# A new start for a kernel of sample-wise mixed 3x3 convolutions

## What was changed

- For the first two images, the mixing on VectorE is left out. TensorE computes the mixed and turned kernels at once, by float32 matmuls of the padded kernels with a selector, a scaled 0/1 matrix that holds the image's exponentials. One call of mix_kernels has 24 matmuls, for one of the two convolutions; there are four calls. ScalarE and VectorE apply the softmax's divisor as they read the sums.
- Of the bank's transposes, those of the second convolution run behind the first call, and six of the eight copies are ScalarE's. The statistics of the first image come ahead of them on VectorE. The small rows and the second set of kernels are loaded from ScalarE's queue.
- The warm-up matmuls are left out. The first three images' conv1 takes two passes (with the high image part, then with the low one), and their normalising and crossing is done in halves.
- The hidden groups rotate through four buffers in place of two; the two new ones reuse the space of the kernels as loaded.
- The orders of all engines up to the third image are written out anew.

```diff
-LAPS = 2
-EARLY = 2
-WARM = 7
+MIXED = 2
+EARLY = 3
 PARTS = 4
...
+        spare = natural[:, :, :, :].rearrange("p a b c -> p (a b c)")
+        hid = [h[:, :, :] for h in hid] + [spare[:, i * SPG * W:(i + 1) * SPG * W].rearrange("p (j w) -> p j w", w=W)
+                                           for i in range(2)]
...
+        def kernels_ps(n):
+            return pg[n] if n < 4 else pg[n - 3]
...
+            def cross1_early(t, part, h):
...
+                for half in range(2):
+                    sp.dma_start(halves(c1[t.parity])[half][:, part, half + b0:half + b1, :].rearrange("p b w -> p (b w)"),
+                                 halves(a1[t.parity])[half][:, part, b0:b1, :].rearrange("p b w -> p (b w)")
+                                 ).then_inc(done, 16)
...
-                    pe.wait_ge(wt_act if n % 2 == 0 else wt_dve, (n - 4) // 2 + 1)
+                    pe.wait_ge(wt_act, n - 2)
...
-            def warm_up():
-                pe.wait_ge(whi_ok, 1)
-                for _ in range(WARM):
-                    nc.tensor.matmul(pset[:, P:2 * P], ident[:, :], same[:, :], start=True, stop=True)
+            def mix_kernels(t, v):
+                k = early_set(t, v)
+                pe.wait_ge(padded_ok[v], 1)
+                pe.wait_ge(selector_ok, t.number + 1)
+                if k == 1:
+                    pe.wait_ge(table_ok, 1)
+                else:
+                    pe.wait_ge(w_early, k - 1)
+                for j in range(6):
+                    kw, row = divmod(j, 2)
+                    for eg in range(2):
+                        for h in range(2):
+                            h0 = 1 - row + 2 * h
+                            last = nc.tensor.matmul(
+                                pset[h * P // 2:(h + 1) * P // 2, j * C:(j + 1) * C],
+                                padded[:, v, eg, kw, h0:h0 + 2, :].rearrange("p h c -> p (h c)"),
+                                selector[t.number][:, eg, :], start=eg == 0, stop=eg == 1)
+                last.then_inc(mixed_ps, 1)
...
+            def early_conv1(s, g, part):
+                if part == HI:
+                    if g == 0:
+                        if s.at_least(MIXED):
+                            pe.wait_ge(w_crossed[s.ring], 32 * crossings(s))
+                        else:
+                            pe.wait_ge(w_early, early_set(s, 0))
+                        pe.wait_ge(crossed1_high[s.ring][0], 32)
+                    elif g == 2:
+                        pe.wait_ge(crossed1_high[s.ring][1], 32)
+                    if s.at_least(2):
+                        pe.wait_ge(fin_ok, (s.number - 2) * GRP + g + 1)
+                    elif s.known(1):
+                        pe.wait_ge(hid_ok, g + 1)
+                    elif g in (2, 4):
+                        pe.wait_ge(wt_dve, g // 2)
                     else:
+                        pe.wait_ge(wt_act, (1, 5, 0, 6)[g])
+                    products(0, s, g, PRODUCTS[:2], *conv1_sides(s, g))
+                else:
+                    if g == 0:
+                        pe.wait_ge(lo_half, s.number + 1)
+                        pe.wait_ge(crossed1_low[s.ring], 32)
+                    elif g == 2:
                         wait_low_part(s)
                     products(0, s, g, PRODUCTS[2:], *conv1_sides(s, g)).then_inc(conv1_ps, 1)
...
-            for n in range(8):
+            first, second, third, fourth, fifth = (Sample(i) for i in range(5))
+            for n in range(4):
                 transpose_kernels(n)
-            gather_rows(Sample(0, 0))
+            gather_rows(first)
             transpose_table()
-            logits(Sample(0, 0))
-            gather_rows(Sample(0, 1))
-            logits(Sample(0, 1))
-            warm_up()
-            first_conv1()
-            conv1_group(Sample(0, 1), 0)
-            gather_rows(Sample(0, 2))
-            conv1_group(Sample(0, 1), 1)
-            conv1_group(Sample(0, 1), 2)
-            conv1_group(Sample(0, 1), 3)
-            logits(Sample(0, 2))
+            logits(first)
+            mix_kernels(first, 0)
+            for n in range(4, 8):
+                transpose_kernels(n)
+            early_conv1(first, 0, HI)
+            gather_rows(second)
+            early_conv1(first, 1, HI)
+            early_conv1(first, 2, HI)
+            logits(second)
+            early_conv1(first, 3, HI)
+            early_conv1(first, 4, HI)
+            mix_kernels(second, 0)
+            for g in range(GRP):
+                early_conv1(first, g, LO)
+            early_conv1(second, 0, HI)
+            gather_rows(third)
+            early_conv1(second, 1, HI)
+            mix_kernels(first, 1)
+            early_conv1(second, 2, HI)
+            logits(third)
+            early_conv1(second, 3, HI)
+            early_conv1(second, 4, HI)
+            for g in range(GRP):
+                early_conv1(second, g, LO)
+            mix_kernels(second, 1)
+            for g in range(GRP):
+                conv2_group(first, g)
+            early_conv1(third, 0, HI)
...
+            def weights_high_early(t, v):
+                act.wait_ge(scale_ok, t.number + 1)
+                act.wait_ge(mixed_ps, early_set(t, v))
+                nc.scalar.activation(wts[t.number % WSETS][STRAIGHT][:, v, HI, :], pset[:, 0:TAPS], ACT.Identity,
+                                     scale=col[t.ring][:, RSUM:RSUM + 1]).then_inc(w_early_hi, 1)
...
-                if not (s.known(0) and g < 2):
-                    act.wait_ge(lo2_ok, s.number * GRP + g - 1)
+                if s.number * GRP + g >= len(hid):
+                    act.wait_ge(lo2_ok, s.number * GRP + g + 1 - len(hid))
...
-            load_kernels()
-            for n in range(0, 8, 2):
-                copy_kernels(n)
-            act.wait_ge(coef_ok, 1)
-            act.wait_ge(pads_ok, 1)
-            high_rows(Sample(0, 0), 0, NB // 2)
-            exponentials(Sample(0, 0))
-            high_rows(Sample(0, 0), NB // 2, NB).then_inc(hi1_ok, 1)
-            normalise(Sample(0, 0))
-            weights_high(Sample(0, 0))
-            exponentials(Sample(0, 1))
-            high_part(Sample(0, 1))
-            normalise(Sample(0, 1))
-            weights_high(Sample(0, 1))
+            first, second, third, fourth, fifth = (Sample(i) for i in range(5))
+            load_kernels(0)
+            load_rows()
+            copy_kernels(0)
+            load_kernels(1)
+            copy_kernels(1)
+            copy_kernels(2)
+            copy_kernels(3)
+            wait_high(first)
+            high_rows(first, 0, NB // 4)
+            exponentials(first)
+            high_rows(first, NB // 4, NB // 2).then_inc(hi_half, 1)
+            high_early(first, 1)
+            normalise_early(first, 0)
+            weights_high_early(first, 0)
+            copy_kernels(4)
+            normalise_early(first, 1)
+            copy_kernels(6)
+            high_early(second, 0)
+            exponentials(second)
+            high_early(second, 1)
+            normalise_early(second, 0)
+            normalise_early(second, 1)
+            weights_high_early(second, 0)
+            for g in range(GRP):
+                hidden(first, g)
+            weights_high_early(first, 1)
+            exponentials(third)
+            cross2(first, 0)
+            cross2(first, 1)
+            hidden(second, 0)
+            hidden(second, 1)
+            high_early(third, 0)
+            high_early(third, 1)
+            hidden(second, 2)
+            weights_high(third)
+            hidden(second, 3)
+            hidden(second, 4)
+            weights_high_early(second, 1)
+            normalise_early(third, 0)
...
+            def shares(t):
+                c = col[t.ring]
+                dve.wait_ge(expo_ok, t.number + 1)
+                link(nc.vector.tensor_tensor(
+                    chosen[t.number][:, :, :], expo[t.ring][:, :].rearrange("p (a g) -> p a g", a=2),
+                    row[:, :, 0].rearrange("p (o g) -> p o g", o=1).to_broadcast([P, 2, G]), ALU.mult))
+                link(nc.vector.tensor_reduce(share[t.number][:, :], chosen[t.number][:, :, :], AX_X, ALU.add))
+                nc.vector.tensor_tensor(
+                    selector[t.number][:, :, :], scaled_pick[:, :].rearrange("p (o c) -> p o c", o=1).to_broadcast([P, 2, C]),
+                    share[t.number][:, :].rearrange("p (a o) -> p a o", o=1).to_broadcast([P, 2, C]),
+                    ALU.mult).then_inc(selector_ok, 1)
+                nc.vector.reciprocal(c[:, RSUM:RSUM + 1], expo[t.ring][:, E:E1]).then_inc(scale_ok, 1)
...
+            def weights_early(t, v):
+                dve.wait_ge(w_early_hi, early_set(t, v))
+                st, cr = wts[t.number % WSETS][STRAIGHT], wts[t.number % WSETS][CROSSED]
+                link(nc.vector.scalar_tensor_tensor(
+                    out=st[:, v, LO, :], in0=pset[:, 0:TAPS], scalar=col[t.ring][:, RSUM:RSUM + 1],
```

(241 more changed lines are left out.)

314 lines of the change are left out of this document (160 added, 154 removed).

## The program it belongs to

```python
# x: (16, 32, 96, 96) float32; 7 experts; every 3x3 kernel is 32 -> 32 channels
def block(x, conv1_w, conv1_b, conv2_w, conv2_b, experts_w1, experts_b1,
          experts_w2, experts_b2, gate_w, gate_b):
    gate = softmax(x.mean(axis=(-2, -1)) @ gate_w.T + gate_b)     # one row of 7 for each image
    kw1 = einsum('be,eoihw->boihw', gate, experts_w1) + conv1_w
    kb1 = gate @ experts_b1 + conv1_b
    kw2 = einsum('be,eoihw->boihw', gate, experts_w2) + conv2_w
    kb2 = gate @ experts_b2 + conv2_b
    out1 = relu(conv3x3_same(x, kw1, kb1))      # each image with its own kernels
    return x + conv3x3_same(out1, kw2, kb2)

def reference(x, ...):
    n = group_norm(x, groups=32, eps=1e-5)      # one channel in each group
    return x + block(n, ...)
```

## The kernel as it stood

| what | value |
|---|---|
| time, median of 3 runs | 353.23 us (352.0 to 355.26) |
| profiled execution: its time, its span | 354.51 us, 352.6 us |
| TensorE matmuls (PE) busy | 309.2 us, 88% |
| VectorE (DVE) busy | 275.0 us, 78% |
| ScalarE (ACT) busy | 253.8 us, 72% |
| GpSimd (POOL) busy | 193.7 us, 55% |
| moved by DMA | 60.87 MB, mean 173 GB/s |
| chain that ended last | PE 63%, DVE 10%, DMA 8%, issue 7%, ACT 7%, POOL 2% |

### Profiler output for the unedited kernel

One profiled execution on the slowest core, in us unless ns is written; L12 is line 12 of the kernel. 1 busy time (PEld: TensorE's weight loads), 2 busy tenths in 40 slices (PEclk: granted clock), 3 DMA queues, 4 the chain that ended last, 5 costly groups with the idle time before them and its releaser, 6 DMA issues.

```text
span 352.6 us, 7761 instructions
## 1 busy us (share of the span) xinstructions
PE 309.2 (88%) x3047; PEld 221.7 (63%) x3047; DVE 275.0 (78%) x587; ACT 253.8 (72%) x294; POOL 193.7 (55%) x208
## 2 busy tenths in 40 slices
PE   1415956399989999999999999999999999999994
PEld 1315744157767688877777777768776877655552
DVE  3699955599979898989897989798988989583432
ACT  2156129888969888888879796969797979774710
POOL 8128607585837575756658483848484848730000
PEclk9999968599999999999999999999999999999999
DMA  8942940497999799999999999999998994765055
GB/s 191 222 79 62 220 106 3 93 200 178 217 229 211 184 213 201 205 191 207 219 212 185 198 208 217 192 211 203 218 201 195 219 210 92 171 137 134 2 136 134
DMA packets 109380, 60.87 MB, mean 173 GB/s; under 512 B 102944, under 2 KB 105248, under 8 KB 109344
## 3 DMA queue, kind: packets, MB, share of 16 engines
q1 hardware_dynamic: 108544, 59.79, 81.6%
q10 hardware_dynamic: 608, 0.59, 0.7%
q0 software_dynamic: 192, 0.01, 0.0%
HBM read 19.47 MB, written 18.87 MB: 109 GB/s over the span
## 4 chain that ended last, share of the span: by engine, by line
PE 63%; DVE 10%; DMA 8%; issue 7%; ACT 7%; POOL 2%; SPq 1%; ACTq 0%; DVEq 0%
PE pg L381 61%; DMA wts<-wts 7%; DVE wts L666 2%; DVE mix L650 2%; PE pg L340 2%; ACT hid L539 2%; DVE stats L607 1%; ACT c L549 1%; DMA natural<-in_L_conv_conv_w 1%; ACT a L501 1%; SPq L297 1%; DVE a L680 1%; ACT a L539 1%; ACT wts L524 1%; POOL col L856 1%
## 5 line engine op out<-in xcount | busy, mean ns | idle before, releaser
L381 PE MATMUL pg<-a,wts 128*64 128x480 f16 (+1 forms) x1440 | 292.6, 364 | 8.1 <-issue 3.6
L381 PE MATMUL pg<-c,wts 128*64 128x480 f16 (+1 forms) x1440 | 293.1, 368 | 0.0
L381 PEld LDWEIGHTS pg<-a,wts 128*64 128x64 f16 x1440 | 155.6, 110 | 46.1 <-issue 5.7
L381 PEld LDWEIGHTS pg<-c,wts 128*64 128x64 f16 x1440 | 154.6, 110 | 44.2 <-issue 1.3
L866 POOL TENSOR_TENSOR a<-xh,a 128x576 f16<-128x576 f32 x64 | 79.3, 1273 | 21.1 <-issue 19.8
L539 ACT ACTIVATE hid<-pg,col 128x480 f32<-128x480 f32 x80 | 52.5, 657 | 47.7 <-PE pg L381 40.0
L650 DVE SCALAR_TENSOR_TENSOR mix<-bank,gate,mix 128x386 f32<-128x386 f32 x96 | 74.9, 781 | 2.4
L549 ACT COPY c<-a 64x2352 f32<-64x2352 f32 (+2 forms) x48 | 71.8, 1497 | 2.3 <-DVE a L680 1.9
L680 DVE TENSOR_TENSOR a<-hid,a 128x480 f16<-128x480 f32 x80 | 53.1, 665 | 20.0 <-ACT a L539 19.6
L695 DVE SCALAR_TENSOR_TENSOR img<-pg,img 128x480 f32<-128x480 f32 (+1 forms) x80 | 48.5, 634 | 25.2 <-PE pg L381 24.4
L851 POOL TENSOR_TENSOR col<-col,minus_half 128x1 f32<-128x1 f32 x16 | 13.7, 855 | 90.6 <-DVE col L623 90.6
(11 more groups left out here) (59 smaller groups left out, 123.0 us busy)
## 6 DMA issues: line engine op xcount, KB each, us to landing
c<-a SPq DMA_DIRECT2D x28, 588.0 KB, 6.5
img<-in_x SPq DMA_DIRECT2D x56, 288.0 KB, 7.0
out<-img SPq DMA_DIRECT2D x60, 180.0 KB, 3.1
out<-img SPq DMA_DIRECT2D x60, 108.0 KB, 2.7
wts<-wts SPq DMA_DIRECT2D x28, 96.0 KB, 3.4
c<-a SPq DMA_DIRECT2D x8, 294.0 KB, 5.6
img<-in_x SPq DMA_DIRECT2D x16, 144.0 KB, 5.0
out<-img SPq DMA_DIRECT2D x4, 120.0 KB, 2.1
```

Source lines behind the costliest of these rows:

```text
L381: last = nc.tensor.matmul(pg[g][side * 64:side * 64 + 64, at:at + nb * W].rearrange("p (b w) -> p b w", w=W), wts[s.c % WSETS][kind][:, v, ...
```

## Measured

Faster: a run takes 2.4% less time than it did.

| kernel | median | runs | ratio to the kernel before, 95% interval |
|---|---|---|---|
| before | 353.6 us | 352.0 to 355.26 us | |
| after | 345.51 us | 344.8 to 345.83 us | 0.9757 (0.9727 to 0.9788) |

The change takes 8.1 us off, 2.4%. The row of before has four runs here; the 353.23 us further up is the median of the first three. The profiled execution of after has a span of 344.0 us, against 352.6.

What follows compares the result with a forecast made beforehand. TensorE was taken to bound the kernel from 74 us on, so only what stands ahead could shrink: 353.2 - 10 (earlier start) - 1, with the second part about even, near 342 us; range 331 to 350 us.

Steps and rivals of the forecast that it cites:

- The start: Wait for the first mixed kernels: exponentials near 16 us, first convolution matmul near 24 us instead of 33.91, 10 us earlier.
- The selector: Opening, after the first image's exponentials: building the selector adds an estimated 1 us before the mixing matmuls.
- The price of mixing on TensorE: Each mixing call, 24 float32 matmuls of two passes: an estimated 5 us, from four such records in 0.40 us.
- The slow clock at the start: TensorE's opening without warm-up matmuls: a slow clock, counted with remaining gaps as together another 3 or 4 us lost.
- The term of three further calls: Stretch from 34 to 74 us: three more mixing calls cost 15 us of TensorE's own time on its path.
- The stretch from 34 to 74 us: TensorE loses 18.5 us there; most should close, but mixing calls, slow clock and gaps offset it: about even.
- the first sentence: From 74 us on TensorE bounds the kernel, busy 99.11 us between 100 and 200 us, 10.24 records per microsecond.
- gaps of 3 or 4 us ahead of 74 us: Before 74 us: remaining gaps, together with the slow clock at the start, cost another 3 or 4 us.

## Review

### Why the prediction was right, and where two of its steps were not

The main cause of the 8.1 us is that VectorE no longer mixes the first two images' kernels. In the kernel before, VectorE set the pace of the opening: it was busy for 30.3 of the 32 us from 15 to 47 us, 12.5 us of them with this mixing. With 14 operations of the old mixing's size, 14.1 us of VectorE's time, put back into the new kernel, it took 362.39 us in place of 345.51: 16.9 us more, and 8.8 us above the kernel before. Two things make this run dearer than the old way: it mixes on TensorE too, for which the 4.1 us below are an estimate, and its operations took 1.6 us longer than those of the kernel before. Without both it would still be some 3 us above the kernel before, so without this relief nothing of the gain is left. That it is the whole cause is not shown: the earlier turn of the first image's statistics and the other new orders were not tried alone; and from 47 to 68 us of the kernel before VectorE itself stood 11.3 us for TensorE and ScalarE, so there it was not VectorE's work that held the rest. The price on TensorE is small: with every mixing matmul issued twice, 6.7 us more of them, the time rose by 4.1 us. Of the other parts, four hidden buffers are worth 2.4 us (347.87 us with two in the new kernel), and the third image's two passes nothing (343.59 us with one).

The prediction said 342 us with a range of 331 to 350, and 345.51 us was measured. Direction and size were right. Point by point:

- The start. It said that the first convolution matmul would come 10 us earlier, near 24 us. It came at 22.95 instead of 33.91, 11.0 us earlier. The exponentials, put near 16 us, began at 16.27. VectorE's relief gives 5.2 us of it: with the old mixing's operations put back, the convolution began at 28.19 us. The other 5.7 us are the rest of the change, above all the earlier statistics. The selector was taken at 1 us and came 1.15 us behind the exponentials, the first mixing call at 5 and took 2.8, splitting and crossing at 2 and took 2.8.
- The price of mixing on TensorE. It said 5 us for a call, scaled from four records that took 0.40 us. The calls took 2.77, 1.54, 1.60 and 1.73 us. A single record of them lasts 0.22 us, but in a row they overlap: the 48 records of the later calls come 32 to 36 ns apart, those of the first 58, and the four of the forecast 100. The term of three further calls, 15 us, was 4.9: too large by 10 us.
- The slow clock at the start. It expected one, since the warm-up matmuls are gone. The kernel before had them, and its first convolution matmuls still took 0.53 us each, until 37.0 us; in the profiled execution of the new kernel the first took 0.35. Where the same opening was profiled again with only the fourth image's wait changed, they took 0.53 us, until about 24 us, and by 34 us that had cost 4 records, 0.4 us.
- The stretch from 34 to 74 us. It said that this would come out about even. With the mixing so cheap, TensorE left 116 more records in it than before, those of the mixing not counted: 11.3 us. By 34 us it already led by 8.2 us, so at 74 us it led by 19.5.
- What stands behind 74 us. Here the step that failed is the first sentence: from 74 us on TensorE bounds the kernel, and the change can only shorten what stands ahead. That was true of before. In the new kernel TensorE reached the fourth image's conv1 before its kernels, which VectorE mixes as ever and the queue crosses, and stood 5.37 us; from 84 to 94 us it left 36 records at a mean granted clock of 0.57. From 74 to 114 us it lost 9.4 us of its lead: 7.2 us more of waits than before had, and an estimated 2 us by the lower clock. The prediction had gaps of 3 or 4 us ahead of 74 us and no term for this.

So the total was right by luck: two errors of about 10 us, one on each side, nearly cancel. The lead of some 10 us at 114 us shrinks further, by small waits, to the 8.6 us between the two profiled spans.

The time given back can't be had by removing that one wait. With the fourth image's conv1 on the third's kernels, so that it had nothing to wait for, the kernel took 342.91 us, only 2.6 us less, as TensorE then waited for the fifth's. With the crossing of the fourth image's kernels issued ahead of the sixth image's load, the wait fell to 1.01 us but that image's statistics held TensorE for 5.3 us, and the time rose to 347.77 us. The lead is lost to the supply of the next images, VectorE's chain and the shared queue together, and not to one transfer. How the 9.4 us divide between VectorE's chain and the queue was not settled.

### What to carry to other kernels

When a change speeds up the opening, follow the next inputs too: the engine that gets ahead will stop where the unchanged supply of kernels, statistics or loads first comes late. Work on the engine that sets the pace of an opening can cost its full time (here 16.9 us for 14.1), even where the page's averages show another engine as the busiest; work on an engine that has waits costs less than its time (here 4.1 us for 6.7). And don't scale a short burst of small matmuls up to a long one: here four records took 100 ns each and 48 in a row 32 to 58.

### What the runs showed of the hardware

- VectorE's mixing operation, with two operands in SBUF, took 1.50 us beside GpSimd's subtraction and 0.63 us as soon as that was over; the three GpSimd operations took 1.43 us each (4.28 us for three). This was measured with the old mixing's operations put back. The Trainium skill, page "SBUF — State Buffer", section "🔬 SBUF: two separate sides", says that the two engines share a pair of ports under an exclusive lock, which a VectorE operation with two SBUF inputs also needs against a GpSimd operation that reads SBUF, and that the loser waits for the whole instruction. The trace agrees: each such pair ran at the pace of one GpSimd operation. In the kernel before, the second image's seven mixing operations took 8.0 us beside that subtraction, and the first's, which ran ahead of it, 4.5; on TensorE the mixing is out of this competition.
- TensorE's clock fell between two waits. After 2.33 us of waiting, which ended at 81.31 us, the matmul records of 384 columns took 0.33 us, and from 82.5 us on 0.52; the granted clock was 0.50, the lower level, from 83 us through the wait of 5.37 us and up to about 92.4 us, 3.7 us after work began again, then 1.00. The Trainium skill, page "TensorE: Matmul & The Clock Gate", section "HAM oscillation — how this bites in real kernels", describes a wait for DMA after which the next piece of work starts at the lower clock. The trace agrees on the start, with 0.53 us for the first matmul record after the 5.37 us against 0.35 us; but here the clock had fallen ahead of that wait.
- The sync engine needed 2.6 us to issue one quarter of an image load (288 KB) at 75.83 us, right behind two issues of 588 KB, against 0.38 to 0.49 us for each eighth of an image (144 KB) at the start of the span. A wait for an issue can hide in such a queue.
